# Two norms and a residual sum moved into PSUM in a graph and LSTM kernel

## Chip, cores and metric

The kernel runs on one core of one Trainium2 chip. The metric is the device time of one execution in microseconds. An execution under the profiler has its own time and a span, the stretch from the first to the last recorded instruction.

## What is computed

The input x is 128 x 128 x 128: batch, node, channel. The first layer is a graph convolution with two batch norms, the second a graph convolution followed by four LSTMs (window lengths p = 1 to 4) that run over the 128 nodes taken as time steps. Each layer's result is added to its input and normalised per row.

```python
    def _L0_gnn_ref(features, A, W1, b1, g1, be1, W2, b2, g2, be2):
        ...
        agg = jnp.einsum('nm,bmd->bnd', A_hat, features)
        x = agg.reshape(-1, d)
        h = jax.nn.relu(_batchnorm(x @ W1.T + b1, g1, be1))
        out = h @ W2.T + b2
        out = _batchnorm(out, g2, be2)
        return out.reshape(b, n, -1)

    def _L1_gnn_ref(x, adj, Wg0, bg0, Wg1, bg1, Wih, Whh, bih, bhh):
        ...
        h = jax.nn.relu(jnp.einsum('ts,bsh->bth', adj, x @ Wg0 + bg0))
        h = jax.nn.relu(jnp.einsum('ts,bsh->bth', adj, h @ Wg1 + bg1))
        Bv, Tv, Hd = h.shape
        for p in range(1, MAX_SKIP + 1):
            nw = Tv // p
            wins = h[:, :nw * p, :].reshape(Bv * nw, p, Hd)
            last = _lstm_last(Wih[p - 1], Whh[p - 1], bih[p - 1], bhh[p - 1], wins)
            idx = jnp.arange(nw) * p + (p - 1)
            h = h.at[:, idx, :].set(last.reshape(Bv, nw, Hd))
        return h
    x = _layernorm(x + _L0_gnn_ref(x, adj, ...), axis=-1)
    x = _layernorm(x + _L1_gnn_ref(x, adj, ...), axis=-1)
```

## The kernel before

The kernel has two parts. The front runs over 32 chunks of 512 columns (four batch items): TensorE (PE) aggregates and multiplies by W1, ScalarE (ACT) copies both halves of the hidden layer to SBUF (`z_copy`, L754), VectorE (DVE) takes their statistics (`z_stats`, L909). With the last chunk's statistics the first batch norm is known (`bn_moments`, `bn_affine`, L919 to L933; GpSimd, POOL, takes the power -1/2 at L1156). Warm-up products (`keep_warm`, L535) run on PE meanwhile. Then ACT rectifies (`relu`, L774) and PE multiplies by W2 (`layer2`, L591), chunk by chunk in float32; DVE copies each result out and takes its statistics (L981, L982). In the same stage ACT and DVE split the LSTM weights into high and low float16 parts (`w_high`, `w_low`). The second batch norm follows the last chunk.

The second part runs over eight groups of 16 batch items, four chunks each. A group goes through these steps, j being the chunk: `yT.j` (second batch norm, ACT L824), `norm1.j` (transposition into PSUM bank j, L685), `sum1` (plus the input, DVE L1089), `stats1`, `moments1` in stages a, b, c (DVE), d (POOL, the power, L1164) and e (DVE, the shift), `apply1`; then the graph convolution `agg1`, `lin1`, `lin2`, `agg2`, each evicted by ACT as a high part and by DVE as a low part (`Lagg1`, `Llin1`, `Llin2`); then LSTM units. Unit 221 is window length 2, step 2, half 1. A unit is `input.221` and `hidden.221` on PE, `gates.221` (ACT, by letters i, f, g, o), `fc`, `ig`, `cell`, `tanh`, `h`, and `hi`, `lo`, the two float16 parts of h that the next unit's products read. At the end `norm2` transposes h into PSUM, `sum2` (DVE L1127) adds the residual, and `stats2`, `moments2`, `apply2` finish the row norm; SP stores the result.

Windows 1 and 2 are thread x, windows 3 and 4 thread y. While y of group g-1 runs, x of group g runs, and the norm of group g+1 is prepared. Thread x has PSUM banks 0 to 3, thread y banks 4 to 7; the last group runs windows 3 and 4 on thread x (names with "+"; "-" is the group before). Every engine works in order, and the order of its steps is written out by hand in strings: `PE_FIRST`, `PE_LOOP`, `PE_LAST` (L106 to L124) and the like for ACT, DVE and POOL. `AWAY` (L206) says which steps another engine than DVE does. The six middle groups run the loop strings. All waits are semaphores; behind a step that waits, its whole engine waits.

The places that matter here: `FIRST_HALVES` (L56, order of the first four rectified halves), `norm1` (L679; for g > 0 it waits until the bank's `Llin1` of the group before is done), `lin2` (L700; waits for `sum1` of the next group), `input` with the first gates of a unit (L633 to L639), `norm2` (L711), `moments` (L1016, over half a group, 8 columns), and SP's loads (L506 to L513).

## Time and profile before

| | us |
|---|---|
| median of three runs (762.05 to 764.51) | 764.5 |
| the profiled execution's own time | 765.77 |
| its span | 764.0 |
| PE busy | 731.2 (96%) |
| DVE busy | 688.7 (90%) |
| ACT busy | 659.9 (86%) |
| POOL busy | 177.5 (23%) |
| share of the chain that ended last: PE, DVE, ACT | 51%, 23%, 20% |

Busy time is an average over stages with different limits. The front ends about 72.6 us into the span, layer 2 at 133.6, the first group's middle at 189, the loop strings end at about 654, and the rest is the last group. An idle engine costs only where the engine that limits the stage waits for it.

### The profile page before, as it was taken

Reading aid. Unit: us, or ns where it says so; the run is one execution under the profiler, and the core shown is the slowest. Engines: PE = TensorE matmul, PEld = TensorE weight load, DVE = VectorE, ACT = ScalarE, POOL = GpSimd, SP = SyncE. Lnnn points to the kernel's source line nnn. Section 1 sums busy time; section 2 is a strip of 40 time slices with the busy share of each in tenths; the row PEclk is TensorE's granted clock in tenths of the full one; section 3 lists DMA queues with packets and bytes.
Section 4 is the critical chain, followed back from the end, with each engine's and each line's share of the span. In section 5 each row is a group of like instructions: output and inputs, shape, how many; then the busy total and the mean of one; then the engine's idle time right before and its main releaser. Section 6 shows DMA issues by size and latency. Waiting matters only on the chain.

```text
span 764.0 us, 14997 instructions
## 1 busy us (share of the span) xinstructions
PE 731.2 (96%) x5384; PEld 486.7 (64%) x5384; DVE 688.7 (90%) x1752; ACT 659.9 (86%) x1374; POOL 177.5 (23%) x152
## 2 busy tenths in 40 slices
PE   8999999898999999999999999999999998999992
PEld 6665444464786567666865686567656865656782
DVE  5999898888899999999999999999999999788798
ACT  6997998589789788988897889889988998798885
POOL 4553000212101421141123112312230223101122
PEclk9999999999999999999999999999999999999996
DMA  6651000301000020002000200020012001000002
GB/s 190 184 176 43 1 1 0 85 27 50 7 1 1 12 101 2 1 15 98 2 1 15 97 1 2 29 84 1 1 42 70 3 1 43 14 1 1 1 2 110
DMA packets 16921, 28.97 MB, mean 38 GB/s; under 512 B 2384, under 2 KB 3536, under 8 KB 16848
## 3 DMA queue, kind: packets, MB, share of 16 engines
q1 hardware_dynamic: 16848, 28.02, 11.5%
q8 instruction: 43, 0.70, 0.4%
q14 instruction: 30, 0.25, 0.1%
HBM read 19.62 MB, written 8.39 MB: 37 GB/s over the span
## 4 chain that ended last, share of the span: by engine, by line
PE 51%; DVE 23%; ACT 20%; issue 4%; POOL 1%; DVEq 0%; ACTq 0%; POOLq 0%
PE ps L533 49%; ACT gbuf_x L807 5%; ACT gbuf_y L807 5%; DVE z L1042 3%; ACT z L807 3%; DVE lst_y L1013 3%; ACT gbuf_x L820 2%; DVE z L1127 2%; PE ps L685 2%; ACT z L833 1%; DVE cell_x L1067 1%; DVE gbuf_x L1061 1%; DVE gbuf_x L1074 1%; DVE gbuf_x L1056 1%; ACT z L820 1%
## 5 line engine op out<-in xcount | busy, mean ns | idle before, releaser
L533 PE MATMUL ps<-z,W 128*128 128x256 f16 (+2 forms) x1872 | 310.2, 317 | 7.5 <-DVE z L1083 7.4
L533 PEld LDWEIGHTS ps<-z,W 128*128 128x128 f16 x1872 | 178.6, 98 | 111.2 <-DVE z L1083 10.2
L807 ACT ACTIVATE gbuf_x<-ps,gbias 128x512 f32<-128x512 f32 (+2 forms) x194 | 119.2, 668 | 4.3 <-PE ps L533 4.2
L807 ACT ACTIVATE gbuf_y<-ps,gbias 128x256 f32<-128x256 f32 (+1 forms) x252 | 114.2, 501 | 8.4 <-PE ps L533 8.3
L533 PE MATMUL ps<-hst_y,W 128*128 128x256 f16 (+1 forms) x840 | 114.5, 286 | 0.0
L807 ACT ACTIVATE z<-ps,gbias 128x336 f32<-128x336 f32 (+2 forms) x178 | 91.7, 577 | 11.6 <-PE ps L533 11.4
L533 PEld LDWEIGHTS ps<-hst_y,W 128*128 128x128 f16 x840 | 81.7, 98 | 21.1 <-DVE hst_y L1083 0.5
L1164 POOL TENSOR_TENSOR lmv_x<-lmv_x,minus_half 128x8 f32<-128x8 f32 x16 | 29.8, 1863 | 168.7 <-DVE lmv_x L1033 168.7
L533 PE MATMUL ps<-hst_x,W 128*128 128x512 f16 (+2 forms) x312 | 60.8, 343 | 0.3 <-DVE hst_x L1083 0.2
L533 PE MATMUL ps<-z,hst_x 128*128 128x512 f32 x128 | 55.5, 594 | 0.8 <-ACT z L775 0.8
L895 DVE SCALAR_TENSOR_TENSOR z<-ps,z 128x512 f16<-128x512 f32 x64 | 43.1, 684 | 12.5 <-ACT z L850 7.1
L533 PE MATMUL ps<-gbuf_y,hst_x 128*128 128x512 f16 x214 | 51.4, 379 | 1.2 <-DVE gbuf_y L895 1.2
L775 ACT ACTIVATE z<-z,bn 128x512 f32<-128x512 f32 x64 | 48.1, 799 | 3.5 <-DVE bn L933 3.5
L820 ACT ACTIVATE gbuf_x<-cell_x 128x512 f32<-128x512 f32 (+2 forms) x57 | 34.9, 612 | 14.3 <-DVE cell_x L1067 13.3
L533 PEld LDWEIGHTS ps<-hst_x,W 128*128 128x128 f16 x312 | 30.2, 98 | 26.3 <-DVE hst_x L1083 1.0
L1074 DVE SCALAR_TENSOR_TENSOR gbuf_x<-gbuf_x 128x512 f32<-128x512 f32 (+2 forms) x57 | 37.6, 659 | 9.6 <-ACT gbuf_x L820 7.6
L533 PEld LDWEIGHTS ps<-z,hst_x 128*128 128x128 f32 x128 | 24.0, 190 | 31.9 <-issue 24.9
L1152 POOL TENSOR_TENSOR gbuf_y<-gbuf_y 128x512 f16<-128x512 f32 x32 | 37.0, 1158 | 25.1 <-ACT gbuf_y L744 25.1
L909 DVE BATCH_NORM_STATS2 hst_y<-z 128x6 f32<-128x512 f32 x64 | 40.9, 680 | 0.3 <-ACT z L754 0.3
L820 ACT ACTIVATE gbuf_y<-cell_y 128x256 f32<-128x256 f32 (+1 forms) x70 | 32.2, 460 | 9.7 <-DVE cell_y L1051 6.5
L1164 POOL TENSOR_TENSOR lmv_y<-lmv_y,minus_half 128x8 f32<-128x8 f32 x16 | 28.6, 1790 | 48.8 <-DVE lmv_y L1033 48.8
L533 PE MATMUL ps<-adj_t,z 128*128 128x128 f32 x256 | 32.4, 280 | 4.4 <-ACT gbuf_x L807 3.0
(158 smaller groups left out, 1405.9 us busy)
## 6 DMA issues: line engine op xcount, KB each, us to landing
gbuf_y<-in_xn_dram SPq DMA_DIRECT2D x32, 256.0 KB, 2.9
z<-in_xn_dram SPq DMA_DIRECT2D x32, 256.0 KB, 3.3
out_dram<-z SPq DMA_DIRECT2D x32, 256.0 KB, 2.0
gbuf_x<-in_WihT_dram SPq DMA_DIRECT2D x4, 256.0 KB, 3.2
gbuf_x<-in_WhhT_dram SPq DMA_DIRECT2D x4, 256.0 KB, 3.1
hst_x<-in_W1T_dram SPq DMA_DIRECT2D x1, 128.0 KB, 2.9
hst_x<-in_W2T_dram SPq DMA_DIRECT2D x1, 128.0 KB, 2.7
wg<-in_Wg_dram SPq DMA_DIRECT2D x2, 64.0 KB, 2.4
```

The costliest lines, as they stand in the source:

```text
L533: return pe.matmul(o, w, m, start=start, stop=stop, skip_group_check=True)
L685: last = pe.transpose(o[:, b * P:(b + 1) * P], yT[:, j % 2, b * P:(b + 1) * P], ident)
L775: a(z[:, h, cols(k)], z[:, h, cols(k)], ACT.Relu, bias=bn1[:, 3, h:h + 1], scale=bn1[:, 2, h:h + 1]).then_inc(r_act, 1)
L807: a(gate_buf(u, q), gate_bank(g, u, q), ACT.Tanh if q == "g" else ACT.Sigmoid, bias=gbias[:, at:at + 1], scale=scale).then_inc(g_a[t], 1)
L820: a(gate_buf(j, "i"), cell[t][:, j.c % 2, 0:j.n], ACT.Tanh).then_inc(tc_a[t], 1)
L895: return v.scalar_tensor_tensor(out=o, in0=full, scalar=scale, in1=high, op0=ALU.mult, op1=ALU.subtract)
L909: v.bn_stats(stats1[:, h, k, :], z[:, h, cols(k)]).then_inc(z_st, 1)
L1013: last = v.bn_stats(lst[t][:, j * CB + b, :], y[:, b * P:(b + 1) * P])
L1042: last = v.tensor_scalar(o[:, at], y[:, at], lmv[t][:, g % 2, 5, k:k + 1], lmv[t][:, g % 2, 6, k:k + 1], ALU.mult, ALU.add)
L1074: v.scalar_tensor_tensor(out=gate_buf(u, "g"), in0=gate_buf(u, "o"), scalar=HS, in1=gate_buf(u, "i"), op0=ALU.mult, op1=ALU.mult).then_inc ...
L1152: gp.tensor_tensor(xp[:, k % 2, 1, :], x_ring[:, k % UNROLL, :], xp[:, k % 2, 0, :], ALU.subtract).then_inc(xl_p, 1)
L1164: gp.tensor_tensor(lmv[t][:, g % 2, 5, some], lmv[t][:, g % 2, 4, some], minus_half[:], ALU.pow).then_inc(rs_p[t], 1)
```

## The change

The first group's input is multiplied by the identity into PSUM ahead of the second batch norm (`first_inputs`), and its `norm1` accumulates on it, so group 0 has no `sum1`. In the last group `res2` does the same with the residual of thread x, so `sum2` on "+" goes. Statistics and applies of these two groups read PSUM, and their moments go chunk by chunk (4 columns). The first batch norm is done by halves: the last chunk's half 0 is copied and measured alone, and four chunks of half 0 are rectified first. The second group's `norm1` waits for `agg2`'s low part of the first group and comes later. Fewer warm-ups stand in the two norms. All orders and `AWAY` are new. Input loads of group 0 wait for four chunks of layer 2, not 32, since `xin` now lies where these chunks' half 1 was. Waits of `moments` and `shifts` (stage e) are counted on separate semaphores. The diff is cut to what the text below speaks of.

```diff
-WARM_LOAD, WARM_DEGREES, WARM_AHAT, WARM_NORM1, WARM_NORM2 = 6, 6, 3, 22, 15
+WARM_LOAD, WARM_DEGREES, WARM_AHAT, WARM_NORM1, WARM_NORM2 = 6, 6, 3, 16, 3
-FIRST_HALVES = ((0, 0), (1, 0), (0, 1), (1, 1))
+FIRST_HALVES = [(k, h) for h in range(2) for k in range(4)]
...
 PE_FIRST = """
-    norm1.0- norm1.1- norm1.2- norm1.3- warm.9 warm.9 agg1.0 agg1.1 lin1.0 lin1.1 norm1.0 agg1.2 lin2.0 agg1.3
-    norm1.1 agg2.0 lin1.2 lin2.1 input.110 agg2.1 norm1.2 lin1.3 lin2.2 norm1.3 input.111 lin2.3 agg2.2 agg2.3
-    input.112 input.113 input.210 input.211 input.220 hidden.220 input.221 hidden.221"""
+    norm1.0- norm1.1- norm1.2- norm1.3- warm.9 warm.9 agg1.0 agg1.1 agg1.2 lin1.0 agg1.3 lin1.1 lin2.0 lin1.2
+    lin2.1 agg2.0 lin1.3 lin2.2 norm1.0 agg2.1 input.110 agg2.2 norm1.1 lin2.3 input.111 agg2.3 input.112 input.113
+    norm1.2 input.210 norm1.3 input.211 input.220 hidden.220 input.221 hidden.221"""
...
 PE_LOOP = """
-    input.441 hidden.441 input.211 norm2.0 norm2.1 input.220 hidden.220 norm2.2 input.221 hidden.221 norm2.3"""
+    agg1.0 agg1.1 agg1.2 input.310 agg1.3 input.311 input.320 lin1.0 lin1.1 hidden.320 lin1.2 norm1.0 input.321
...
+    hidden.441 input.211 norm2.0 norm2.1 input.220 hidden.220 norm2.2 norm2.3 input.221 hidden.221"""
...
 PE_LAST = """
...
-    input.441+ hidden.441+ norm2.0+ norm2.1+ norm2.2+ norm2.3+"""
...
+    hidden.440+ res2.0+ input.441+ hidden.441+ norm2.0+ res2.1+ norm2.1+ res2.2+ norm2.2+ res2.3+ norm2.3+"""
...
 ACT_FIRST = """
+    yT.0- yT.2- yT.3- yT.0 yT.1 apply1.0- apply1.1- apply1.2- agg1.1 agg1.2 lin1.0 agg1.3 lin1.1 lin2.0 lin2.1
+    agg2.0 lin1.3 lin2.2 yT.2 agg2.1 gates.110.igo agg2.2 tanh.110 yT.3 lin2.3 gates.111.igo agg2.3 tanh.111
...
 ACT_LOOP = """
...
-    gates.211.o gates.441.o tanh.441 hi.441 tanh.211 gates.220.figo apply1.3 tanh.220 gates.221.fig hi.220 apply2.0
+    gates.310.igo gates.311.igo agg1.1 agg1.2 tanh.310 agg1.3 yT.0 lin1.0 tanh.311 gates.320.fi lin1.1 gates.320.g
...
+    apply1.2 gates.220.f hi.211 gates.220.ig apply1.3 gates.220.o apply2.0 tanh.220 gates.221.fig hi.220
     gates.221.o tanh.221 apply2.1"""
...
 DVE_FIRST = """
+    yT.1- stats1.0- moments1.0-.a stats1.1- moments1.0-.b moments1.0-.c moments1.1-.a moments1.1-.b stats1.2-
+    moments1.0-.e moments1.1-.c moments1.2-.a moments1.2-.b stats1.3- moments1.1-.e moments1.2-.c moments1.2-.e
+    moments1.3-.a moments1.3-.b moments1.3-.c agg1.0 moments1.3-.e Lagg1.0 apply1.3- Lagg1.1 Llin1.0 Lagg1.2
+    Lagg1.3 Llin1.1 Llin2.0 lin1.2 Llin1.2 agg2.0 Llin2.1 Llin1.3 sum1.0 Llin2.2 stats1.0 agg2.1 c1.110 sum1.1
+    agg2.2 h.110 Llin2.3 stats1.1 c1.111 hi.110 agg2.3 h.111 lo.110 hi.111 c1.112 lo.111 c1.113 moments1.0.a h.112
...
 DVE_LOOP = """
...
-    stats2.0 h.441 c1.211 stats2.1 h.211 fc.220 hi.211 moments2.0.a lo.211 ig.220 moments2.0.b sum2.2 moments2.0.c
-    cell.220 stats2.2 h.220 apply1.2 fc.221 moments2.0.e ig.221 sum2.3 stats2.3 cell.221 moments2.1.a moments2.1.b
-    moments2.1.c h.221 hi.221 lo.221 moments2.1.e apply2.2 apply2.3"""
...
+    sum2.0 stats2.0 lo.210 h.441 h.211 sum2.1 hi.441 stats2.1 moments2.0.a moments2.0.b moments2.0.c fc.220 ig.220
+    cell.220 moments2.0.e sum2.2 sum2.3 stats2.2 stats2.3 moments2.1.a h.220 fc.221 moments2.1.b ig.221
+    moments2.1.c cell.221 lo.220 h.221 moments2.1.e hi.221 lo.221 apply2.2 apply2.3"""
...
 DVE_LAST = """
...
-    cell.441+ sum2.0+ sum2.1+ h.441+ stats2.0+ stats2.1+ moments2.1.e moments2.0+.a moments2.0+.b sum2.2+
-    moments2.0+.c sum2.3+ stats2.2+ stats2.3+ moments2.0+.e moments2.1+.a moments2.1+.b moments2.1+.c apply2.2
-    apply2.3 moments2.1+.e apply2.2+ apply2.3+"""
...
+    fc.441+ ig.441+ cell.441+ stats2.0+ moments2.1.e h.441+ moments2.0+.a hi.441+ moments2.0+.b stats2.1+
+    moments2.0+.c moments2.1+.a apply2.2 moments2.1+.b stats2.2+ moments2.1+.c moments2.0+.e moments2.2+.a
+    stats2.3+ moments2.2+.b moments2.1+.e moments2.2+.c moments2.3+.a apply2.3 moments2.3+.b moments2.3+.c
+    moments2.2+.e apply2.2+ moments2.3+.e apply2.3+"""
...
 POOL_LOOP = """
-    c1.311 fc.320 moments1.0.d lo.420 c1.110 lo.430 fc.441 moments1.1.d lo.210 lo.441 moments2.0.d lo.220
-    moments2.1.d"""
+    c1.310 c1.311 fc.320 lo.321 moments1.0.d fc.420 fc.421 lo.420 fc.430 moments1.1.d c1.211 lo.441 moments2.0.d
+    lo.211 moments2.1.d"""
...
 AWAY = {
-    "c1": {"p": {"110", "311", "311+"}},
-    "fc": {"p": {"320", "320+", "321+", "440+", "441"}},
-    "hi": {"a": {"113", "210", "220", "320", "321", "321+", "330+", "331", "411+", "420+", "421", "421+", "430", "431", "431+", "440", "441", "441+"}},
-    "lo": {"p": {"210", "220", "420", "420+", "421+", "430", "441", "441+"}},
+    "c1": {"p": {"211", "310", "311"}},
+    "fc": {"p": {"320", "420", "421", "430", "430+", "431+"}},
+    "hi": {"a": {"112", "113", "210", "211", "220", "310+", "311+", "330+", "410", "411", "420", "420+", "421+", "430+", "431+"}},
+    "lo": {"p": {"211", "310+", "321", "420", "430+", "441", "441+"}},
-    "agg1": {"a": {0, 1, 2, 3}},
-    "lin1": {"a": {0, 1, 2, 3}},
+    "agg1": {"a": {1, 2, 3}},
+    "lin1": {"a": {0, 1, 3}},
     "lin2": {"a": {0, 1, 2, 3}},
-    "apply1": {"a": {1, 3}},
-    "apply2": {"a": {0, 1}},
+    "apply1": {"a": {"0-", "1-", 2, "2-", 3}},
+    "apply2": {"a": {0, "0+", 1, "1+"}},
 }
...
-        x1 = carve(0, 3 * GC).rearrange("p (t c) -> p t c", t=3)
-        opA = carve(6144, GC, F16).rearrange("p (j l c) -> p j l c", j=GCH, l=2)
+        xin = carve(0, GCH * CH).rearrange("p (j c) -> p j c", j=GCH)
...
+        def by_chunk(t, g):
+
+            return g == (0 if t == "x" else GROUPS - 1)
...
+        def moment_rows(t, g, h):
+            n = CB if by_chunk(t, g) else HALF
+            return slice(h * n, (h + 1) * n)
...
+        def first_sum(g, j):
+
+            return ps[:, j, :] if g == 0 else xin[:, j, :]
+
+        def second_sum(g, j):
+
+            return ps[:, bank0["y"] + j, :] if late(g) else x1[:, g % 3, cols(j)]
...
-            sp.wait_ge(o_mm, CHUNKS)
+            sp.wait_ge(o_mm, GCH)
             for j in range(GCH):
                 sp.dma_start(xin[:, j, :], xn[:, cols(j)]).then_inc(ld_xin[j], 16)
 
             def load(g):
                 for j in range(GCH):
-                    sp.wait_ge(*chunk_done("apply1", x1_s, g - 1, j))
+                    sp.wait_ge(*(apply_done("apply1", x1_s, g - 1, j) if g > 1 else (tr_t, j + 1)))
...
+                    if k == CHUNKS - 1 and h == 0:
+                        last.then_inc(z_mm0, 1)
...
+            def first_inputs(j):
+                pe.wait_ge(ld_xin[j], 16)
+                pe.wait_ge(o_cp, CHUNKS - UNROLL + j + 1)
+                mm(ps[:, j, :], ident, xin[:, j, :], True, False)
+
+            first_inputs(0)
+            first_inputs(1)
+            first_inputs(2)
             keep_warm(bias1_w[:], bias1_x[:, :, :].rearrange("p b c -> p (b c)"), WARM_NORM2)
-            pe.wait_ge(o_cp, CHUNKS)
+            first_inputs(3)
...
                     if kind == "norm1":
-                        if g > 0:
+                        if g == 1:
+                            pe.wait_ge(h0l_d, chunk_no(0, j))
+                        elif g > 1:
                             pe.wait_ge(rl_d, chunk_no(g - 1, j))
-                        pe.wait_ge(yT_a, chunk_no(g, j))
+                        if (g, j) == (0, 1):
+                            pe.wait_ge(yT_d, 1)
+                        else:
+                            pe.wait_ge(yT_a, chunk_no(g, j) - (g > 0 or j > 1))
                         for b in range(CB):
-                            last = pe.transpose(o[:, b * P:(b + 1) * P], yT[:, j % 2, b * P:(b + 1) * P], ident)
+                            at = slice(b * P, (b + 1) * P)
+                            if g == 0:
+                                last = mm(o[:, at], yT[:, j % 2, at], ident, False, True)
+                            else:
+                                last = pe.transpose(o[:, at], yT[:, j % 2, at], ident)
...
+                    elif kind == "res2":
+                        pe.wait_ge(y2_d, g * GCH + j + 1)
+                        mm(ps[:, bank0["y"] + j, :], ident, x1[:, g % 3, cols(j)], True, False)
...
-                        if late(g):
-                            pe.wait_ge(y2_d, g * GCH + j + 1)
-                        else:
+                        if not late(g):
                             pe.wait_ge(g_a[t], gate_count(g, unit(4, 4, 1, t), BANK_GATE[j]))
                         for b in range(CB):
                             r, k = divmod(j * CB + b, BI)
                             of = [by_time(H[:, g % 2, part, :])[:, r, :, k] for part in range(2)]
-                            mm(o[:, b * P:(b + 1) * P], of[0], idh[:], True, False)
+                            mm(o[:, b * P:(b + 1) * P], of[0], idh[:], not late(g), False)
...
-            z_copy(CHUNKS - 1)
+            k = CHUNKS - 1
+            act.wait_ge(z_mm0, 1)
+            a(z[:, 0, cols(k)], ps[:, 2 + 2 * (k % 2), :], ACT.Copy, scale=1.0 / WS).then_inc(z_cp0, 1)
+            act.wait_ge(z_mm, k + 1)
+            a(z[:, 1, cols(k)], ps[:, 3 + 2 * (k % 2), :], ACT.Copy, scale=1.0 / WS).then_inc(z_cp, 1)
...
-            w_high(0)
-            w_high(1)
-            for k in range(2, CHUNKS):
+            for k in range(UNROLL, CHUNKS):
                 for h in range(HALVES):
                     relu(k, h)
+                w_high(k - UNROLL)
+            for k in range(CHUNKS - UNROLL, CHUNKS):
                 w_high(k)
...
+                if h == 1:
+                    z_stats(CHUNKS - 2, 1)
+                    z_stats(CHUNKS - 1, 1)
+                bn_moments(stats1[:, h, :, :].rearrange("p k s -> p (k s)"), z_st, HALVES * CHUNKS - (3 if h == 0 else 0), mv1[:, h, :],
                            bn1[:, :, h], v1[:, 0, h:h + 1], bn1_d, h * BN_STEPS)
                 if h == 0:
-                    z_stats(CHUNKS - 1, 1)
+                    z_stats(CHUNKS - 3, 1)
...
-                if k:
-                    w_low(k - 1)
+                if UNROLL < k < 25:
+                    w_low(k - UNROLL - 1)
+                elif 25 <= k < 30:
+                    w_low(2 * k - 30)
+                    w_low(2 * k - 29)
...
+                    elif kind == "yT":
+                        dve.wait_ge(bn2_d, BN_STEPS)
+                        dve.wait_ge(o_cp, CHUNKS)
+                        v.tensor_scalar(yT[:, j, :], z[:, 0, cols(j)], bn2[:, 2, 0:1], bn2[:, 3, 0:1], ALU.mult,
+                                        ALU.add).then_inc(yT_d, 1)
...
-                        norm_stats("x", g, xin[:, j, :], j, y_d, chunk_no(g, j), st_d)
+                        if g == 0:
+                            norm_stats("x", g, first_sum(g, j), j, tr_t, chunk_no(g, j), st_d)
+                        else:
+                            norm_stats("x", g, first_sum(g, j), j, y_d, chunk_no(g - 1, j), st_d)
...
```

## Rows read from the trace of the kernel before

**Rows 1.** Stages: start:end and us; PE, PEld, DVE, ACT, POOL busy (instructions); PE clock, DMA share, GB/s.
```profile
80.06:133.50 53.44, 53.44 (x125) 23.49 (x126) 49.79 (x115) 50.82 (x95) 0.00 (x0) 1.00 0.00 1
145.33:189.35 44.02, 39.26 (x266) 22.21 (x266) 37.35 (x95) 36.64 (x67) 8.78 (x5) 1.00 0.12 37
203.62:654.20 450.58, 441.49 (x3440) 307.19 (x3439) 423.77 (x1126) 400.62 (x879) 104.07 (x77) 1.00 0.08 27
429.42:504.01 74.59, 73.78 (x576) 51.41 (x575) 70.05 (x189) 67.09 (x148) 17.98 (x13) 1.00 0.09 29
654.20:740.00 85.80, 85.80 (x676) 61.02 (x675) 68.25 (x158) 73.78 (x168) 11.37 (x13) 1.00 0.01 1
740.00:764.00 24.00, 10.45 (x98) 8.43 (x96) 20.35 (x83) 12.97 (x34) 8.60 (x7) 0.73 0.24 88
```

**Rows 2.** Timeline of the first norm: start, us, engine, line, operation [idle before, releaser].
```profile
72.60 1.02 ACT L754 ACTIVATE z<-ps 128x1024 f32<-128x1024 f32 x1 [0.81 <-PE ps L533]
...
73.72 0.69 DVE L909 BATCH_NORM_STATS2 hst_y<-z 128x6 f32<-128x512 f32 x1 [0.31 <-ACT z L754]
...
76.95 1.52 ACT L775 ACTIVATE z<-z,bn 128x512 f32<-128x512 f32 x2 [2.82 <-DVE bn L933]
...
79.19 1.52 ACT L775 ACTIVATE z<-z,bn 128x512 f32<-128x512 f32 x2 [0.73 <-DVE bn L933]
```

**Rows 3.** Timeline of the second norm and the first group, PE, ACT, POOL.
```profile
133.47 3.40 PE L533 MATMUL ps<-bias_x,bias_w 128*128 128x512 f16 x15
...
135.69 0.55 POOL L1156 TENSOR_TENSOR bn<-bn,minus_half 128x1 f32<-128x1 f32 x1 [57.04 <-DVE bn L925]
...
136.91 4.01 ACT L824 ACTIVATE yT<-z,bn 128x512 f32<-128x512 f32 x5 [5.99 <-DVE bn L933]
...
137.86 1.28 PE L685 MATMUL ps<-cst,yT 128*128 128x128 f32 x8 [0.99 <-ACT yT L824]
...
142.27 1.65 POOL L1164 TENSOR_TENSOR lmv_x<-lmv_x,minus_half 128x8 f32<-128x8 f32 x1 [6.03 <-DVE lmv_x L1033]
...
145.33 2.05 PE L533 MATMUL ps<-adj_t,z 128*128 128x128 f32 x16 [0.68 <-DVE z L1042]
...
151.57 1.16 PE L533 MATMUL ps<-adj_t,z 128*128 128x128 f32 x8 [0.57 <-DVE z L1042]
...
176.56 4.69 PE L533 MATMUL ps<-z,W 128*128 128x512 f16 x21 [1.93 <-DVE z L1083]
```

**Rows 4.** Waits of PE, 203.62 to 654.2 (us, times, longest); timeline of one boundary.
```profile
PE ps L533 <- DVE z L1083: 5.4, 6, 1.8
PE ps L533 <- ACT gbuf_x L807: 3.0, 3, 1.0
...
488.02 0.66 PE L533 MATMUL ps<-idh,z 128*128 128x128 f16 x8
...
489.16 1.65 ACT L841 ACTIVATE z<-z,lmv_y 128x128 f32<-128x128 f32 x4 [0.29 <-DVE lmv_y L1035]
...
489.64 0.68 DVE L1127 TENSOR_TENSOR z<-ps,z 128x512 f32<-128x512 f32 x1
490.36 0.87 DVE L1013 BATCH_NORM_STATS2 lst_y<-z 128x6 f32<-128x128 f32 x4
...
494.60 3.15 PE L533 MATMUL ps<-z,W 128*128 128x336 f16 x21 [0.72 <-DVE z L1083]
```

**Rows 5.** Timeline: steps of POOL and of DVE that ran at the same time.
```profile
200.41 0.90 POOL L1174 TENSOR_TENSOR z<-z,cell_y 128x336 f32<-128x336 f32 x1 [3.03 <-ACT z L807]
...
200.43 1.07 DVE L1079 CAST hst_y<-gbuf_y 128x336 f16<-128x336 f32 x1
...
488.95 1.80 POOL L1180 TENSOR_TENSOR z<-gbuf_x,z 128x512 f16<-128x512 f32 x1 [1.50 <-ACT z L847]
```

**Rows 6.** Timeline of the tail, PE and DVE.
```profile
751.69 1.93 PE L533 MATMUL ps<-idh,z 128*128 128x128 f16 x16 [2.42 <-POOL z L1180]
...
758.83 2.14 DVE L1042 TENSOR_SCALAR z<-z,lmv_y 128x128 f32<-128x128 f32 x8
```

More of the change, by code:

```diff
@@ new lines @@
+    gates.310.igo gates.311.igo agg1.1 agg1.2 tanh.310 agg1.3 lin1.0 lin1.1 tanh.311 lin2.0 gates.320.f lin1.3
+    gates.320.i lin2.1 gates.320.go agg2.0 lin2.2 lin2.3 agg2.1 agg2.2 tanh.320 gates.321.f agg2.3 gates.321.ig
+    gates.110.igo gates.321.o gates.111.ig tanh.321 tanh.110 gates.111.o tanh.111 gates.112.igo gates.113.ig
+    tanh.112 gates.330.f gates.113.o gates.330.i tanh.113 gates.330.g hi.112 gates.330.o gates.210.i hi.113
+    tanh.330 gates.210.g gates.331.fig gates.210.o tanh.210 gates.211.igo hi.210 gates.331.o tanh.331 tanh.211
@@ L224 @@
 THREAD = {"yT": "w", "norm1": "w", "sum1": "w", "stats1": "w", "moments1": "w", "apply1": "w",
-          "norm2": "y", "sum2": "y", "stats2": "y", "moments2": "y", "apply2": "y"}
+          "res2": "y", "norm2": "y", "sum2": "y", "stats2": "y", "moments2": "y", "apply2": "y"}
 def name(u):
@@ L702, in turn_c @@
                         pe.wait_ge(rl_d, chunk_no(g, j))
[L703 to L704 removed]
+                        if gw is not None and gw > 1:
+                            pe.wait_ge(y_d, chunk_no(gw - 1, j))
                         mm(o, bias2_w[:], bias2_x[:, :, :].rearrange("p b c -> p (b c)"), True, False)
```

238 lines of the change are left out of this document (124 added, 114 removed).

## The prediction

> **What bounds it now.** I read the table of stages first [rows 1]. TensorE (PE) never stops in the second-layer stage (53.44 us busy of 53.44) and in the last group up to 740 us (85.80 of 85.80). In the loop over groups it is busy 441.49 of 450.58 us, so 9.1 us of idle time are spread over six group boundaries. It waits in four places only: at the two batch norms, in the first group (39.26 busy of 44.02), at the boundaries, and in the tail after 740 us. So the change can earn there and nowhere else, unless it takes products off PE; it takes none off, and adds a few. Then I read each place in the timeline: the first norm [rows 2], the second norm and the start of the first group [rows 3], one boundary and the list of waits [rows 4], VectorE (DVE) beside GpSimd (POOL) [rows 5], the tail [rows 6]. The sum is made against the profiled execution's 765.77 us (span 764.0, 1.77 around it); the median of the runs shown, 764.5, is 1.27 lower, and the forecast is given on that level.
>
> **First norm, by halves.** Now the last chunk's two halves leave PSUM in one ACT copy of 1.02 us, ending at 73.62; statistics follow, half 0 may be rectified at 76.95 and half 1 at 79.19, and the layer runs on without a gap from 80.06 [rows 2]. After: half 0 has three of the six products, so it is ready about 0.75 us sooner, and its copy is half as wide (0.6 by that row). Statistics of half 0 start near 72.5 in place of 73.72, 1.2 us earlier, and so does everything up to the first product of layer 2. DVE then owes half 1 three statistics in place of one, two more at 0.6 apart, 1.2 us: half 1 is ready at 79.2 as now. In between ACT rectifies four chunks of half 0 (0.76 each) and PE runs their four products from about 76.7. A product of that layer is two instructions of 53.44/125 = 0.43 us [rows 1], so 3.4 us, until 80.1. PE thus reaches 80.06 with eight of its 128 instructions done where it now has four: 4 x 0.43 = **1.7 us**. Ends: 0.5 (half 1 comes 1.2 us later, should DVE's extra statistics queue badly) and 1.8. The weight splitting that is moved (ACT high parts four chunks later, DVE low parts later and doubled in five chunks) is covered: ACT and DVE are busy 50.82 and 49.79 of 53.44 in the stage, and POOL is idle. If the cover were gone, each chunk would cost its excess over 1.71 us, at most 0.15 for five chunks.
>
> **Second norm.** Offsets count from the end of layer 2, 133.63, just after the first warm-up product starts. Now: first yT from 3.3, transposes from 4.2, sums, two chunks' statistics, moments, the power, apply, first aggregation at 11.70 [rows 3]. After: the input is already in PSUM. Four identity products of 512 columns are eight instructions of 0.43, 3.4 us, plus three warm-up products at 0.22 (3.40/15 [rows 3]): PE is through by 4.1, when the first yT is ready; the cover is just enough. Their four loads go out during layer 2, where the DMA share is 0.00 [rows 1], and nothing is queued on SP behind them but the second group's loads, which now wait for the first group's products, earlier than now; no cost. The accumulating product of a chunk is eight instructions of 2.05/16 = 0.128, 1.02 us against 0.64 for a transposed one, 0.4 more; it ends at 5.3. The sum is gone. Statistics 0.87 (that of a chunk [rows 4]), then on DVE in order: two small steps, the next chunk's statistics 0.87, four small steps: 7.75. The power over four columns lies between 0.55 (one column) and 1.65 (eight) [rows 3]; in proportion 1.0, so 8.8. DVE is in the third chunk's statistics until 9.1; apply on ACT 9.35 to 11.0, so an aggregation could start at 11.05. But PE's order keeps eighteen warm-ups (4.1 us) ahead of it, and the fourth accumulating product ends at 8.3, each yT waiting for a buffer: the aggregation starts at 12.4, 0.7 later than now: **-0.7 us** (ends -1.5 and 0.6).
>
> **First group.** From first aggregation to loop start PE is idle 4.76 us of 44.02 [rows 1]. 1.93 is one wait, for the last low part of period one [rows 3]; the other 2.8 come because chunks 2 and 3 are normalised 6 us after chunks 0 and 1 (products at 151.57 against 145.33). After, ACT applies chunks 0 to 2 at 1.6 us each (apply2.0 is such a step [rows 4]), so that chunk 2 can be multiplied at 14.25 where it now is at 17.9, and DVE applies chunk 3. By the time the warm-ups are over PE is fed without a gap: 2.7 of the 2.8 goes. The second group's transposes, four of 0.45, wait now for the bank's last use; two of them fall into the stretch of the 1.93 wait and fill it: 0.9. **3.6 us** (ends 0.7 and 4.8: the first if ACT's three applies in a row hold up its other evictions, the second if all idle time goes). Both parts together give 2.9. Behind the new wait stand agg2 and the first gate products; it is met by DVE's low part of the same chunk, just issued.
>
> **Boundaries in the loop.** PE's own waits there are 5.4 us for DVE's low part of unit 221 and 3.0 us for ACT's last gate of that unit [rows 4], 8.4 of the 9.1. The chain: hidden.221 ends when norm2.3 starts, 488.02. ACT runs apply2.0 (489.16, 1.65 us) ahead of the last gate, DVE runs sum2.3 (0.68) and statistics (0.87) ahead of the cell; the low part is ready 6.5 us later, and PE, with norm2.3, four aggregations and one input unit as cover, waits 0.72 until 494.60. In the new orders apply2.0 stands ahead of tanh.220, and all four sums and statistics ahead of h.220, before the unit's gates. The chain loses at least 1.5 us, to about 5.0; norm2.3 (0.5) leaves the cover, which is then four aggregations and input.310, about 5.2. The margin is 0.2 us, so I take three quarters of the 8.4: **6.2 us** (ends: -6, and 9.1, PE's floor). The price is on DVE: by the lists of steps it gains eight hi, three lo, one c1, one fc, one agg1 and one lin1 per iteration and gives away five hi, two lo, two c1 and three fc, net three steps; at its mean (70.05/189 = 0.37) 1.1 us, at the longest (0.68) 2.0. It is busy 70.05 of 74.59, so it still fits into 74.0. ACT loses five steps and is no bound.
>
> **Tail.** Now two sums (0.68 each, as at the boundary) stand ahead of the last h, and two more with their statistics behind the last norm products (751.69); DVE's applies end at 760.97 [rows 6]. After, the sums are gone and moments go by chunk, but four identity products of 0.86 are new: the first costs PE about 0.4 ahead of input.441+, two run in the idle time, and the last stands between two norm products behind the last low part. Followed step by step DVE ends at 759.75 with PE at full clock: 1.2 - 0.4 = **0.9 us**. This stage has a granted clock of 0.73; at the lower level the last identity product takes 1.7 us and the gain is nothing (ends -0.5 and 2).
>
> Sum: 1.7 - 0.7 + 3.6 + 6.2 + 0.9 = 11.7. 765.77 - 11.7 = 754.1, on the level of the median 752.8.
>
> **Rivals.** *The boundary's idle time only moves.* For it: the margin of 0.2, and hidden.221 now directly followed by an aggregation that needs its gate i read out. Against it: three quarters of the chain's excess was apply2.0 and the sums. Gain 5.5: 759.0.
> *DVE becomes the bound.* Place: the loop, at the low parts that hidden products wait for. DVE keeps its present idle time (4.5 us an iteration, waits for ACT and PE) and takes 1.1 to 2.0 us more, so an iteration is 70.6 + 1.55 + 4.5 = 76.6 against 75.1: +9 over six, less 5.5 earned elsewhere: 768. It decides from an iteration of 76.0 on. For it: POOL goes from 13 to 15 steps, and a copy of 336 columns took 1.07 us on DVE while a POOL product of 0.90 ran; two such meetings add at most 2.1 [rows 5]. Against it: DVE has idle time spread over each iteration, and its new steps replace waits for ACT.
> The Trainium skill (GPSIMD Engine Reference, Key points) says that POOL shares its SBUF interfaces with DVE and contends with some of its modes and with two-input instructions. The trace agrees with the stretched copy; if every two-input step beside POOL were stretched like it, this rival would be the forecast, but the two-input sum at 489.64 keeps 0.68 inside a POOL step of 1.80 [rows 4, 5].
> *The clock falls.* Six and twelve warm-up products fewer stand in the two waits, and in the tail the granted clock did fall to 0.73 after PE paused [rows 1, 6]. Half the clock on 5 us of products costs 2.5 to 5: 757. Against it: identity products fill what the warm-ups leave.
> The Trainium skill (TensorE: Matmul & The Clock Gate, What's actually happening) calls the throttled state the default that activity releases; by that rule this rival holds if the pause before the first accumulating product is felt.
> *The accumulation does not pay.* If the new first-group order leaves ACT late everywhere and the boundaries gain half: 761 to 764.
>
> **Numbers.** Chances: forecast 0.50, idle moves 0.27, clock 0.05, does not pay 0.11, DVE bound 0.07. A measurement of this kernel tells about 0.5%, 3.8 us, from no change; the first three end below 760.7. So faster 0.82, same 0.11, slower 0.07. The range 748.5 to 761.0 takes in the first three with the better ends of boundaries and first group, and leaves out the last two.
>
> **What would show it.** Right: layer 2 dense and 1.7 us sooner; first aggregation 12.4 us after its end and then no wait before input.210; loop start some 4.6 us sooner; iterations near 74.0 with no wait of PE for the low part of 221; DVE's last apply 1 us closer to the last product. Wrong: iterations of 75 or more with PE waiting on DVE's low parts elsewhere, or a granted clock below 1.00 before 740 us.

## The result, and the profile after

The changed kernel takes 762.66 us (median of 8 runs, 761.58 to 762.77) where the kernel before takes 764.5 (8 runs, 762.05 to 767.96): a ratio of 0.9965, 95% interval 0.9949 to 0.9981: 2.7 us faster by that ratio, 1.8 by the two medians. On another chip the same pair stood at 0.9981 (0.9968 to 0.9995). The forecast was 752.8. The profiled execution of the changed kernel took 761.58 us with a span of 759.7, and in this pair of traces the change is 4.3 us of span. Most helper lines have moved: products L533 are now L571, gates L807 are L870, low parts L1083 are L1158, aggregation low parts L895 are L958, DVE's applies L1042 are L1117, the shift step L1035 is L1110, POOL's power L1164 is L1255.

The stages of the changed kernel, in the form of [rows 1]: second layer; first aggregation to loop start; six loop iterations; one of them; last group to 740 us; tail.

```profile
76.61:131.69 55.08, 55.08 (x128) 24.30 (x129) 51.38 (x122) 52.25 (x97) 0.55 (x1) 1.00 0.06 20
143.83:183.10 39.27, 37.73 (x267) 22.39 (x266) 36.48 (x89) 33.16 (x60) 7.19 (x5) 1.00 0.04 10
183.10:635.81 452.71, 442.85 (x3445) 308.54 (x3443) 433.31 (x1134) 392.81 (x853) 100.92 (x89) 1.00 0.08 27
408.84:484.58 75.74, 73.95 (x574) 51.38 (x575) 72.79 (x192) 65.59 (x143) 17.27 (x15) 1.00 0.09 29
...
740.00:759.70 19.70, 10.40 (x78) 6.67 (x75) 16.84 (x85) 10.78 (x28) 8.16 (x7) 0.85 0.29 107
```

The front earned what it should, and the loop lost half of it. The loop starts, with the first aggregation of the next group, at 183.10 us where it was 189.35 [rows 1]: 6.25 sooner. Six iterations then take 452.71 us, 75.45 each, where the same six took 449.37 before (the row below): 3.34 lost. DVE's busy time in them has grown by 13.2 us, 2.2 an iteration, and ACT's has fallen by 7.4. From the loop's end to the end of the span it is 123.89 us in place of 125.28, 1.4 earned. -6.25 + 3.34 - 1.4 = -4.3.

The same six iterations of the kernel before:

```profile
189.35:638.72 449.37, 442.32 (x3444) 308.26 (x3445) 420.11 (x1110) 400.21 (x876) 103.45 (x77) 1.00 0.08 26
```

Where PE waits in the loop, in the list of waits of the changed kernel (us, times, longest):

```profile
PE ps L571 <- DVE z L958: 8.4, 6, 1.4
PE ps L571 <- ACT gbuf_x L870: 2.2, 6, 0.4
```

The waits of [rows 4], 5.4 us for the low part of unit 221 and 3.0 for its last gate, are gone. In their place stand 8.4 us for an aggregation's low part (L958), 1.4 at each of six boundaries, and 2.2 for ACT's gates. One boundary in the timeline of the changed kernel:

```profile
252.38 1.15 POOL L1271 TENSOR_TENSOR hst_x<-z,hst_x 128x512 f16<-128x512 f32 x1
252.44 1.11 DVE L1110 TENSOR_TENSOR lmv_y<-lmv_y 128x8 f32<-128x8 f32 x1
...
253.59 1.65 ACT L904 ACTIVATE z<-z,lmv_y 128x128 f32<-128x128 f32 x4 [0.54 <-DVE lmv_y L1110]
...
261.35 0.69 DVE L1158 TENSOR_TENSOR z<-gbuf_x,z 128x512 f16<-128x512 f32 x1
...
261.96 3.34 DVE L1117 TENSOR_SCALAR z<-z,lmv_y 128x128 f32<-128x128 f32 x8
...
262.13 3.16 PE L571 MATMUL ps<-z,W 128*128 128x336 f16 x21
262.42 0.90 POOL L1260 TENSOR_TENSOR cell_y<-gbuf_y 128x336 f32<-128x336 f32 x1 [1.64 <-ACT gbuf_y L870]
263.81 0.90 POOL L1260 TENSOR_TENSOR cell_y<-gbuf_y 128x336 f32<-128x336 f32 x1 [0.50 <-ACT gbuf_y L870]
...
265.22 0.68 DVE L1186 CAST z<-ps 128x512 f16<-128x512 f32 x1
...
265.93 1.29 DVE L958 SCALAR_TENSOR_TENSOR z<-ps,z 128x512 f16<-128x512 f32 x2
...
266.68 0.39 PE L571 MATMUL ps<-bias_x,bias_w 128*128 128x512 f16 x1 [1.39 <-DVE z L958]
```

Read it from the last row up. PE starts the first linear layer at 266.68, 1.39 us late, because DVE made the low part of the first aggregated chunk (L958) from 265.93 on, behind its high part (the copy L1186 at 265.22, which ACT made before). Both stand behind the last two applies of norm 2 (261.96), which take 3.34 us where eight such steps took 2.14 [rows 6], and which meet two POOL steps of 0.90 on the way. Ten microseconds earlier a step of 128x8 elements takes 1.11 us on DVE, beside a POOL step of 1.15; the apply on ACT waits for it.

The first norm, the second norm and the tail of the changed kernel, in the timeline:

```profile
72.38 0.60 ACT L828 ACTIVATE z<-ps 128x512 f32<-128x512 f32 x1
...
75.65 2.93 ACT L838 ACTIVATE z<-z,bn 128x512 f32<-128x512 f32 x4 [2.17 <-DVE bn L999]
...
76.61 4.17 PE L571 MATMUL ps<-z,hst_x 128*128 128x512 f32 x9 [0.82 <-ACT z L838]
...
79.22 1.52 ACT L838 ACTIVATE z<-z,bn 128x512 f32<-128x512 f32 x2 [0.64 <-DVE bn L999]
```

```profile
131.69 2.74 PE L571 MATMUL ps<-z,cst 128*128 128x512 f32 x6
...
135.99 4.12 PE L571 MATMUL ps<-cst,yT 128*128 128x128 f32 x32
139.94 4.05 PE L571 MATMUL ps<-bias_x,bias_w 128*128 128x512 f16 x18
143.83 2.84 PE L571 MATMUL ps<-adj_t,z 128*128 128x128 f32 x24
...
170.39 4.69 PE L571 MATMUL ps<-z,W 128*128 128x512 f16 x21 [1.16 <-DVE z L1158]
```

```profile
748.91 0.71 PE L571 MATMUL ps<-idh,z 128*128 128x128 f16 x8 [0.47 <-POOL z L1271]
...
755.83 1.36 DVE L1117 TENSOR_SCALAR z<-ps,lmv_y 128x128 f32<-128x128 f32 x4
```

The second half is rectified at 79.22 (79.19 before [rows 2]), and PE has worked on the first half since 76.61. Layer 2 ends 1.8 us sooner (131.69 against 133.47 [rows 3]). The first aggregation starts at 143.83, 12.1 us behind it. DVE's last apply ends at 757.19, 3.8 us sooner than before [rows 6].

### The profile page after: what moved, and what is told of

Its sections match the earlier page's. It is cut to its first block, busy times and chain, and to the rows that moved or that the text cites. A ratio compares the mean times of both kernels' runs of the same rounds, so it can differ in the third digit from the quotient of the medians.

```text
span 759.7 us, 15038 instructions
## 1 busy us (share of the span) xinstructions
PE 734.0 (97%) x5398; PEld 488.9 (64%) x5398; DVE 700.5 (92%) x1789; ACT 648.8 (85%) x1343; POOL 174.4 (23%) x167
## 4 chain that ended last, share of the span: by engine, by line
PE 71%; DVE 20%; ACT 4%; POOL 3%; issue 2%; DVEq 0%; ACTq 0%; POOLq 0%
PE ps L571 69%; DVE z L1117 3%; DVE lst_y L1085 3%; POOL lmv_y L1255 3%; DVE z L1213 2%; PE ps L742 1%; DVE lmv_y L1110 1%; DVE gbuf_x L1149 1%; DVE z L1158 1%; ACT gbuf_x L870 1%; ACT z L870 1%; DVE z L958 1%; DVE z L1149 1%; ACT gbuf_y L870 1%; DVE z L1154 1%
## 5 line engine op out<-in xcount | busy, mean ns | idle before, releaser
L571 PE MATMUL ps<-z,W 128*128 128x256 f16 (+2 forms) x1872 | 310.3, 318 | 1.8 <-DVE z L1158 1.2
L571 PEld LDWEIGHTS ps<-z,W 128*128 128x128 f16 x1872 | 177.6, 98 | 104.7 <-DVE z L1158 3.3
L870 ACT ACTIVATE gbuf_y<-ps,gbias 128x256 f32<-128x256 f32 (+1 forms) x252 | 113.3, 497 | 13.0 <-PE ps L571 10.8
L870 ACT ACTIVATE gbuf_x<-ps,gbias 128x512 f32<-128x512 f32 (+2 forms) x194 | 120.2, 660 | 4.6 <-PE ps L571 4.3
L571 PE MATMUL ps<-hst_y,W 128*128 128x256 f16 (+1 forms) x840 | 115.0, 286 | 0.3 <-DVE hst_y L1158 0.3
L870 ACT ACTIVATE z<-ps,gbias 128x336 f32<-128x336 f32 (+2 forms) x178 | 90.7, 561 | 14.0 <-PE ps L571 13.4
L571 PEld LDWEIGHTS ps<-hst_y,W 128*128 128x128 f16 x840 | 81.3, 98 | 23.9 <-DVE hst_y L1158 1.4
L571 PE MATMUL ps<-hst_x,W 128*128 128x512 f16 (+2 forms) x312 | 60.9, 343 | 0.4 <-DVE hst_x L1158 0.2
L571 PE MATMUL ps<-z,hst_x 128*128 128x512 f32 x128 | 55.2, 593 | 0.8 <-ACT z L838 0.8
L571 PE MATMUL ps<-gbuf_y,hst_x 128*128 128x512 f16 x208 | 50.1, 379 | 0.9 <-DVE gbuf_y L958 0.9
L571 PEld LDWEIGHTS ps<-hst_x,W 128*128 128x128 f16 x312 | 30.1, 98 | 26.8 <-DVE hst_x L1158 1.6
L958 DVE SCALAR_TENSOR_TENSOR z<-ps,z 128x512 f16<-128x512 f32 x64 | 43.2, 683 | 3.7 <-ACT z L913 1.9
L571 PEld LDWEIGHTS ps<-z,hst_x 128*128 128x128 f32 x128 | 24.1, 190 | 31.6 <-issue 26.4
L1255 POOL TENSOR_TENSOR lmv_x<-lmv_x,minus_half 128x8 f32<-128x8 f32 (+1 forms) x18 | 29.5, 1640 | 62.5 <-DVE lmv_x L1103 62.5
L1255 POOL TENSOR_TENSOR lmv_y<-lmv_y,minus_half 128x8 f32<-128x8 f32 (+1 forms) x18 | 32.0, 1776 | 42.7 <-DVE lmv_y L1103 42.7
L571 PE MATMUL ps<-bias_x,bias_w 128*128 128x512 f16 x85 | 29.2, 380 | 8.4 <-DVE z L958 8.4
L571 PEld LDWEIGHTS ps<-adj_t,z 128*128 128x128 f32 x256 | 30.2, 192 | 6.6 <-ACT gbuf_x L870 5.2
```

Source lines behind the costliest of these rows:

```text
L571: return pe.matmul(o, w, m, start=start, stop=stop, skip_group_check=True)
L870: a(gate_buf(u, q), gate_bank(g, u, q), ACT.Tanh if q == "g" else ACT.Sigmoid, bias=gbias[:, at:at + 1], scale=scale).then_inc(g_a[t], 1)
L958: return v.scalar_tensor_tensor(out=o, in0=full, scalar=scale, in1=high, op0=ALU.mult, op1=ALU.subtract)
L1255: gp.tensor_tensor(lmv[t][:, g % 2, 5, some], lmv[t][:, g % 2, 4, some], minus_half[:, 0:some.stop - some.start], ALU.pow).then_inc(rs_p[t ...
```

## The experiments

Ratios are to runs of the kernel before on the same chip. Each diff is cut to the loop; the first and the last group were changed alike where they hold the same steps. Two theories ran against each other. *Queue*: the loop loses by what stands ahead of the first aggregation's copy and low part in DVE's order. *Load*: DVE is simply full, and wherever a wait is taken away it turns up again. A third, *contention*, was that POOL's steps stretch DVE's.

**Applies behind the low part** (e1).

```diff
 DVE_LOOP
-    agg1.0 Lagg1.0 Lagg1.1 h.310 hi.310 lo.310 Lagg1.2
+    agg1.0 Lagg1.0 apply2.2- Lagg1.1 h.310 hi.310 lo.310 apply2.3- Lagg1.2
...
-    moments2.1.e hi.221 lo.221 apply2.2 apply2.3
+    moments2.1.e hi.221 lo.221
```

> The last two chunk applies of norm 2 (8 steps on DVE, 3.3 us) move from ahead of the copy and the low part of the first aggregation to behind them, in every iteration; nothing else changes. Queue theory (PE's 8.4 us of waits for that low part come from the place of these applies in DVE's order): the wait before lin1.0, 1.4 us six times, goes; iterations fall from 75.7 to about 74.4 and the time from 762.7 to 755 (753 to 757). Load theory (DVE is simply full, 92% busy): the wait turns up elsewhere, at the hidden products of the next units, and the time stays at 761 to 763.

Measured 759.37 where the kernel before took 762.46: 0.9957 (0.9943 to 0.9970), not to be told from the changed kernel. Waits of PE in the loop:

```profile
PE ps L744 <- DVE z L1201: 4.3, 5, 0.9
PE ps L573 <- ACT gbuf_x L872: 2.3, 6, 0.4
```

The wait before lin1.0 is gone, and half of it is back 5 us later, at the transposes of norm 1 (L744), for a low part that now stands behind the applies. The iterations get only 0.3 us shorter. The place of the applies alone is not the cause.

**Copy on ACT** (e2).

```diff
-    "agg1": {"a": {1, 2, 3}},
+    "agg1": {"a": {0, 1, 2, 3}},
...
 ACT_LOOP
-    gates.310.igo gates.311.igo agg1.1
+    agg1.0 gates.310.igo gates.311.igo agg1.1
```

> Only the copy of the first aggregated chunk goes back from DVE to ACT, at the head of ACT's order; the low part of that chunk stays on DVE behind the applies. Queue theory: the chain is shorter by the copy alone, 0.68 us an iteration; the wait before lin1.0 falls from 1.4 to 0.7, the time by about 4 to 758.5. If the copy's engine were the whole cause, the wait would go and the time would be 754. If ACT's gates become late by the 0.6 us of the copy, PE waits for gates instead and the time stays at 762.

Measured 757.44, 0.9933 (0.9920 to 0.9945). Iterations fall from 75.7 to 74.87. The six iterations, and PE's waits:

```profile
183.80:632.41 448.61, 443.34 (x3445) 308.42 (x3443) 429.39 (x1128) 394.77 (x859) 101.34 (x89) 1.00 0.08 27
```

```profile
PE ps L571 <- ACT gbuf_x L870: 2.4, 6, 0.4
PE ps L571 <- ACT gbuf_y L870: 1.5, 6, 0.2
PE ps L571 <- DVE z L958: 1.3, 6, 0.2
```

The wait for L958 falls from 8.4 to 1.3 us, more than the copy's 6 x 0.68 = 4.1, and waits for gates take up a part of that. The six iterations are 4.1 us shorter (448.61 against 452.71). The first begins behind no boundary of the loop and is as long as before (73.9), so this one move to DVE cost 0.8 us in each of the other five.

**Two products off POOL** (e3).

```diff
-    "c1": {"p": {"211", "310", "311"}},
+    "c1": {"p": {"211"}},
...
 DVE_LOOP
-    agg1.0 Lagg1.0 Lagg1.1 h.310
+    agg1.0 Lagg1.0 c1.310 Lagg1.1 c1.311 h.310
```

> The two products i*g of units 310 and 311 go from POOL to DVE, behind the low part of the first aggregation: POOL then does nothing while DVE runs the eight applies, and DVE gets 1.0 us more work in each iteration. Contention theory (POOL's two steps of 0.90 us stretch the applies from 2.14 to 3.3 us): the applies take 2.2 us and the wait before lin1.0 falls from 1.4 to 0.3; the time falls by 4 to 6, to 757 to 759, unless the later tanh of 310 costs again. Load theory: DVE's 1.0 us more an iteration shows as 6 us more, 768. If the applies stay at 3.3 us, POOL is not what stretches them.

Measured 759.48, 0.9959 (0.9947 to 0.9972). The eight applies, with nothing on POOL:

```profile
338.06 2.14 DVE L1117 TENSOR_SCALAR z<-z,lmv_y 128x128 f32<-128x128 f32 x8
```

2.14 us in place of 3.34. DVE has two products of 0.50 us more in each iteration, and yet the iterations are half a microsecond shorter (75.2 to 75.5). The time cannot be told from that of the whole change, but that POOL stretches the applies is shown, and load, which foretold 768, missed by far.

**The front alone** (e4): first norm by halves and the new first group, with the loop's and the last group's orders, engines and PSUM use of the kernel before. The first group's steps had to follow the old choice of engines.

> The changed front alone: first norm by halves, first group's input added in PSUM with moments by chunk, the new order of the first group; the loop and the last group run in the order and on the engines of the kernel before. If the front is worth what the loop's start showed (183.10 against 189.35), the time is 764.5 - 6.2 = 758.3 (757 to 760), faster than the changed kernel. If the loop gives the gain back whatever its order (its pace being set by something that does not start sooner), 762 to 764.

Measured 758.07, 0.9944 (0.9932 to 0.9957), below the whole change's 0.9965 and 0.9981. Its loop starts at 186.09 us, 2 later than in e1 to e3 on the same chip, and its iterations take 74.6:

```profile
186.09:632.48 446.39, 442.19 (x3446) 307.99 (x3444) 416.91 (x1109) 400.39 (x876) 105.38 (x77) 1.00 0.08 26
```

So the old loop keeps what this front earns, and it is the new loop that gives the front's gain away. Not all of the distance is the front's: the six iterations are 3.0 us shorter than in the first trace of the kernel before (449.37), because none of them takes 75.6 us here (last section).

**Without the eighteen warm-ups** (e5).

```diff
-    norm1.0- norm1.1- norm1.2- norm1.3- warm.9 warm.9 agg1.0
+    norm1.0- norm1.1- norm1.2- norm1.3- agg1.0
```

> The changed kernel without the eighteen warm-up products ahead of the first aggregation of the first group. If they hold the aggregation back, as forecast (12.4 us after layer 2 with them, 11.05 without), the aggregation starts 1.0 to 1.3 us sooner, and the time falls from 762.7 to 761.5, or stays where a later wait in the first group (1.16 us for the last low part of period one) takes the gain up. If the clock needs them, the granted clock shows below 1.00 between 136 and 150 us and the first group's products take longer: 764 to 766.

Measured 762.05, 0.9991 (0.9983 to 1.0000): nothing gained. The aggregation in the timeline of this run, then the stretch of those products in this run and in the changed kernel with its warm-ups:

```profile
142.50 4.63 PE L571 MATMUL ps<-adj_t,z 128*128 128x128 f32 x24 [2.29 <-ACT z L896]
```

```profile
142.50:147.20 4.70, 4.70 (x26) 4.54 (x27) 3.27 (x13) 3.37 (x10) 1.90 (x2) 0.64 0.02 7
```

```profile
143.83:146.70 2.87, 2.87 (x26) 2.76 (x25) 2.02 (x8) 1.91 (x5) 1.01 (x1) 1.00 0.00 0
```

The aggregation starts 1.33 us sooner, and its 24 products take 4.63 us in place of 2.84, at a granted clock of 0.64 over the stretch where it is 1.00 with the warm-ups (0.64 lies between the two levels, 1.2 and 2.4 GHz: part of it ran at the lower). PE had paused for 2.3 us just before. Both of the effects that I expected are there, and they cancel: the loop starts at 183.17 against 183.10.

**Front and tail around the old loop** (e6): e4 with the last group's sum in PSUM and moments by chunk.

> The changed front and the changed tail (last group's sum added in PSUM, moments by chunk) around the loop of before. Against the run with the front alone (0.9944 of the time before) the tail should earn 1.0 to 1.5 us, as the traces of before and after show between the last low part and the end (12.37 against 10.85): 0.9925, some 756.6 where before is 762.5. If the tail's gain came from the new order of the last group and not from the sum in PSUM, 0.994 again.

Measured 757.16, 0.9931 (0.9918 to 0.9943), 0.0013 below e4: 1.0 us, at the lower end of what I expected, though the two runs were on different chips and their intervals overlap. The spans behind the last loop iteration are 122.5 and 123.8 us.

**Shift step later** (e7), on top of e2.

```diff
 DVE_LOOP
-    cell.220 moments2.0.e sum2.2 sum2.3 stats2.2 stats2.3 moments2.1.a h.220
+    cell.220 sum2.2 sum2.3 stats2.2 stats2.3 moments2.0.e moments2.1.a h.220
...
 ACT_LOOP
-    gates.220.o apply2.0 tanh.220 gates.221.fig hi.220
+    gates.220.o tanh.220 gates.221.fig hi.220 apply2.0
```

> On top of the run with the copy on ACT: DVE's step of 128x8 elements that makes the shifts of norm 2 for chunks 0 and 1 goes behind the sums and statistics of chunks 2 and 3, and ACT's apply of chunk 0 behind the next tanh. In its present place that step takes 1.11 us in place of 0.17, because it starts while POOL runs a low part of 1.15 us. Contention theory with DVE as bound: 0.94 us of DVE's time is free again in each iteration, which falls from 74.87 towards 74.0, and the time to 0.987 of before (752.5 where before is 762.5). If DVE's order at the boundary is the bound and not its load, the iteration stays near 74.9 and the time at 0.993.

Measured 756.63, 0.9927 (0.9915 to 0.9938): no gain over e2. The step itself did what contention says:

```profile
403.44 1.28 DVE L1213 TENSOR_TENSOR z<-ps,z 128x512 f32<-128x512 f32 x2
...
403.50 1.16 POOL L1271 TENSOR_TENSOR hst_x<-z,hst_x 128x512 f16<-128x512 f32 x1
...
406.19 0.15 DVE L1110 TENSOR_TENSOR lmv_y<-lmv_y 128x8 f32<-128x8 f32 x1
```

It takes 0.15 us in its new place, and the two sums now beside POOL's step of 1.16 keep 0.64 each: they read one input from PSUM. But ACT's apply had to move with it, and PE waits 1.0 us per iteration for the gates behind it.

**Both** (e8): e7 with the two products of e3 on DVE.

> The run before this one, with the products i*g of units 310 and 311 on DVE as well: POOL leaves the applies alone (2.14 us in place of 3.3), and DVE gets two products of 0.50 us. Contention theory: DVE's time per iteration falls by 1.15 and rises by 1.0, so the time is that of the run before within 1 us; load theory, which counts steps only: 6 us slower than it.

Measured 754.71, 0.9896 (0.9883 to 0.9909), iterations 74.36. The waits for DVE are gone, with more steps on DVE than in e7; one wait per iteration is left:

```profile
PE ps L571 <- ACT gbuf_y L870: 5.8, 6, 1.0
```

**One apply of ACT later** (e9), on top of e8, with SP's loads ahead of its stores as in e12 below.

```diff
 ACT_LOOP
-    lin2.0 gates.321.o gates.330.fi
+    lin2.0 apply2.1- gates.321.o gates.330.fi
...
-    gates.221.o tanh.221 apply2.1
+    gates.221.o tanh.221
```

> The fastest run so far (copy on ACT, shift step later, two products off POOL) left one wait of PE at each boundary: 0.97 us before unit 311's gate products, for gates of unit 310 that ACT reads only after its apply of chunk 1 (1.64 us). Here that apply goes behind the second linear layer's first copy of the next iteration, where ACT has 1.6 us of idle time, and the next loads go ahead of the stores in SP's queue, as these now wait longer. Queue theory: the wait goes, iterations fall from 74.36 to 73.4 to 73.7, the time to 0.983 to 0.985 of before (750). Load theory: DVE, busy 70.75 of 74.36, turns up as the next wait and the time stays at 0.9896.

Measured 759.81, 0.9955 (0.9943 to 0.9968): slower than e8, iterations 75.26. Both theories missed:

```profile
PE ps L575 <- ACT gbuf_y L874: 4.6, 5, 0.9
PE ps L575 <- DVE z L1162: 2.5, 6, 0.4
```

The 1.0 us before unit 311 went, and 0.9 came back where PE needs the last gate of unit 321: I had put the apply ahead of that gate, and ACT's idle time lies behind it. The low part of unit 221 shows again too, 0.4, as ACT's other apply (chunk 0) stands ahead of that unit's last gate since e7; in e8 PE's longer wait just ahead of it covered this. These waits make up 0.4 of the 0.9 by which the iteration grew. The rest is 0.45 more of PE's busy time (73.85 against 73.40), which no run takes apart.

**The changed kernel and the one before, again** (e10, e11), beside e9 on one chip.

> The changed kernel once more, beside the run before this one on the same chip: 0.9965 of before, iterations 75.6 to 75.9, and the wait of 1.4 us before lin1.0 in each.

> The kernel before once more, for its trace on this chip: if its loop always alternates between iterations of 74.6 and 75.6 us, as in the first profile, the 3.0 us by which the loop of before ran faster behind the changed front come from the front; if it does not alternate here, they are a difference between executions.

e10: 762.10, 0.9981 (0.9968 to 0.9995), iterations 75.6 to 76.0, the same wait. e11: 764.66 in one run, four of the loop's iterations at 74.6 and one at 75.6, where the first trace had two and three (the first iteration, 73.4 in both, left out). The loops of both, e10 first:

```profile
183.94:636.70 452.76, 442.83 (x3446) 308.28 (x3444) 433.55 (x1134) 392.83 (x853) 100.87 (x89) 1.00 0.08 27
```

```profile
190.27:637.61 447.34, 442.29 (x3445) 308.01 (x3445) 418.11 (x1110) 400.21 (x876) 104.77 (x77) 1.00 0.08 26
```

On this chip the loop starts 6.3 us sooner and loses 5.4 of them. So an iteration of 75.6 is not fixed by the old loop's orders, which are the same in every execution; the last section shows what it is.

**Both applies of ACT in idle stretches** (e12), on top of e8.

```diff
 ACT_LOOP
-    lin2.0 gates.321.o gates.330.fi
+    lin2.0 gates.321.o apply2.0- gates.330.fi
...
-    tanh.330 lin1.3
+    tanh.330 apply2.1- lin1.3
...
-    gates.220.o tanh.220 gates.221.fig hi.220 apply2.0 gates.221.o tanh.221 apply2.1
+    gates.220.o tanh.220 gates.221.fig hi.220 gates.221.o tanh.221
...
             load(1)
+            load(2)
             for g in range(1, GROUPS - 1):
-                load(g + 1)
+                if g + 2 < GROUPS:
+                    load(g + 2)
                 store(g - 1)
```

> Again on the fastest run (0.9896 of before, iterations of 74.36 with 0.97 us of PE's wait for ACT): both applies that ACT makes for norm 2 go into ACT's two idle stretches of the next iteration, the first behind the last gate of unit 321 (1.61 us idle there), the second ahead of the second chunk of the first linear layer (1.35 us idle there), with the loads ahead of the stores in SP's queue. The run before moved one of them a single gate too early and paid 0.92 us for that gate. Queue theory: no wait is left at the boundary, iterations 73.4 to 73.8, the time 0.983 to 0.986 of before. If ACT, like DVE, has no stretch that is free in fact, a wait turns up behind the new places and the time is 0.99 or more.

Measured 750.66 where the kernel before takes 763.38: 0.9834 (0.9818 to 0.9851), faster than both kernels. No wait of PE is left in its loop. One iteration of it:

```profile
403.12:476.49 73.37, 73.37 (x576) 51.42 (x575) 70.70 (x193) 66.00 (x144) 15.37 (x13) 1.00 0.10 30
```

PE is busy 73.37 of 73.37 us. DVE, 70.70 busy, keeps up with that, with four more steps per iteration than in [rows 1]. The load theory is out. SP's queue was changed along with the applies, and what each is worth by itself was not measured.

## Why the forecast missed

**First norm**: right. Forecast 1.7, measured 1.8, in the way that was told: half 0 rectified first, half 1 no later than before.

**Second norm**: right in kind, 0.4 too dear. The aggregation starts 12.1 us behind layer 2, where before it was 11.9 (145.33 less 133.47 [rows 3]): 0.3 lost, not 0.7. That the warm-ups hold it is shown (e5), and also that the clock falls without them, the mechanism of the third rival; in the change itself the granted clock stayed at 1.00 in that stretch.

**First group**: 3.6 forecast, 39.27 us against 44.02, so 4.75, at the upper bound of 4.8. PE's idle time fell by 3.2 us (4.76 to 1.54) in the way that was told: ahead of input.210 next to none is left, and the wait of 1.93 before input.211 shrank to 1.16, where the forecast's 0.9 would have left 1.0. Its busy time fell by 1.5 with the same number of products, which I had not counted and which no run takes apart. That part of the gain is luck.

**Boundaries in the loop**: the step that failed, -6.2 forecast and +3.3 measured (+5.4 in e10 and e11, and +6.3 against the old loop of e4, 446.39 us). The chain to the low part of unit 221 was read rightly, and its wait went. Two things were wrong behind it. First, DVE's new steps were priced by their number, "net three steps", against DVE's idle time. "One agg1" among them is the copy that lin1.0 waits for, and it was put behind the two applies. I named what the applies no longer delayed and never asked what now stood behind them. e2 prices that: 0.8 us an iteration. Second, contention was set aside with the sum at 489.64 [rows 4, 5] as evidence. That sum reads one input from PSUM, as e7's sums do, and says nothing of steps with both inputs in SBUF. DVE has three more steps an iteration, as I had counted (191 against 188 in each of the last five; the first differs by nine), 1.1 us at the 0.37 that I took. The rest of its 2.2 us is meetings with POOL, steps of the two engines at the same time: the applies lose 1.2 (3.34 against 2.14) and the shift step 0.9 (1.11 against 0.17) at all boundaries, where the kernel before lost that at three of six, while other meetings of the old order are gone.

The forecast of 74.0 for an iteration was within the reach of the parts: e12, with the same products, runs at 73.37. The rival in which DVE becomes the bound named the engine, and the signs given for a wrong forecast came true (iterations of 75 or more, PE waiting on DVE's low parts elsewhere). The place it named, the low parts that hidden products wait for, was not the one: the wait came at an aggregation's low part, before lin1.0. Its price came from load, 76.6, where 75.5 was measured, and e12 shows that load was not it.

The Trainium skill (GPSIMD Engine Reference, Key points), weighed in the forecast, speaks of contention with DVE's two-port modes and with instructions that have two SBUF inputs. The trace agrees with just that rule: in the changed kernel, from 183 to 745 us, 34 of 35 such DVE steps (two SBUF inputs, or an apply from SBUF) that began while POOL ran a product or a low part (from 10 ns behind its start to 150 ns ahead of its end) were held (took over 1.2 times their usual length), and none of 77 statistics or steps with a PSUM input. The forecast spoke of two-input steps and left out that both inputs must lie in SBUF; so it took the sum at 489.64 for evidence against the rival, which it is not.

**Tail**: right. 0.9 forecast; from the last low part to DVE's last apply it is 8.3 us in place of 9.3 (748.85 to 757.19 against 751.63 to 760.97), and the end follows 0.5 sooner behind it. What the sums in PSUM and the moments by chunk are each worth was not taken apart.

## What to carry to other kernels

A step that changes engines is priced by what stands ahead of it in its new queue and by who waits for it, not by its length against that engine's idle time; so ask of every step that you move, and of every step left behind it. Before a POOL step is moved or added, look which DVE steps will run beside it and where each of their inputs lies. Work that nobody waits for (here the applies, which only a store needs) belongs into an idle stretch of its engine, exactly behind the step that ends ahead of it: one place too early made e9's iterations 0.9 us longer than e8's, where e12's are 1.0 shorter.
